# Expert stage as a straight list of 36 tiles, with GpSimd's scales for two tiles at once

**Trace summary.** The page is one execution under the profiler, slowest core; times in us unless marked ns, Lnnn a source line. Parts: engine busy times, 40 slices in busy tenths (PEclk is TensorE's granted clock), DMA queues, the critical chain, the costliest instruction groups (busy, mean ns, idle before and its releaser), DMA issues.

```text
span 684.3 us, 11204 instructions
## 1 busy us (share of the span) xinstructions
PE 559.5 (82%) x3285; PEld 462.2 (68%) x3294; DVE 404.4 (59%) x796; ACT 308.7 (45%) x626; POOL 205.2 (30%) x417
## 2 busy tenths in 40 slices
PE   1898999987456646656537999999999999999996
PEld 1797979786323323333315889988898889988895
DVE  2687888855957654677734464456534654456325
ACT  2646565654035655777722343435235422425122
POOL 2404050504068768767736101400050001000000
PEclk9999999996855797698956999999999999989998
DMA  7643627251600001021163330321215022121000
GB/s 239 194 171 87 206 77 229 85 159 46 192 12 20 9 0 32 24 98 63 69 219 123 114 123 1 83 103 63 93 40 128 17 77 77 38 85 61 32 1 32
DMA packets 28156, 60.23 MB, mean 88 GB/s; under 512 B 4627, under 2 KB 15253, under 8 KB 27989
## 3 DMA queue, kind: packets, MB, share of 16 engines
q1 hardware_dynamic: 25252, 52.07, 23.7%
q0 software_dynamic: 2176, 5.52, 3.2%
q10 hardware_dynamic: 688, 2.16, 0.9%
HBM read 53.96 MB, written 5.78 MB: 87 GB/s over the span
## 4 chain that ended last, share of the span: by engine, by line
PE 65%; POOL 13%; issue 8%; DVE 7%; ACT 3%; POOLq 1%; SPq 1%; DMA 1%; DVEq 0%; ACTq 0%
PE bank L755 20%; PE bank L729 13%; PE bank L561 8%; PE bank L736 6%; PE bank L533 6%; POOL xg L1789 3%; POOL mst L1836 3%; POOL mst L1832 2%; POOL mst L1834 1%; PE bank L782 1%; PE bank L765 1%; PE bank L506 1%; SPq L323 1%; PE bank L725 1%; PE bank L483 1%
## 5 line engine op out<-in xcount | busy, mean ns | idle before, releaser
L1605 DVE SCALAR_TENSOR_TENSOR ring_lo<-bank,ring_hi 128x512 fp32r<-128x512 f32 (+1 forms) x128 | 71.1, 556 | 114.5 <-ACT ring_hi L1116 114.4
L1116 ACT ACTIVATE ring_hi<-bank 128x512 fp32r<-128x512 f32 (+1 forms) x128 | 62.9, 492 | 149.1 <-PE bank L729 79.1
L755 PE MATMUL bank<-ring_hi,sw 128*128 128x512 f32 x256 | 91.9, 400 | 0.3 <-issue 0.3
L729 PE MATMUL bank<-x_hi,sw 128*128 128x512 f32 x240 | 87.8, 410 | 0.0
L755 PEld LDWEIGHTS bank<-ring_hi,sw 128*128 128x128 f32 x256 | 49.4, 193 | 12.5 <-issue 1.1
L1859 POOL TENSOR_TENSOR xs<-gat,bias_b 128x1024 f32<-128x1024 f32 (+1 forms) x4 | 9.6, 2394 | 158.4 <-DVE gat L1487 158.4
L729 PEld LDWEIGHTS bank<-x_hi,sw 128*128 128x128 f32 x240 | 47.0, 196 | 11.0
L1447 DVE SCALAR_TENSOR_TENSOR hf<-bank,mst,g_sb 128x512 f32<-128x512 f32 x36 | 27.0, 751 | 45.6 <-ACT g_sb L1032 45.6
L1552 DVE TENSOR_TENSOR tw_lo<-raw,tw_hi 128x1024 fp32r<-128x1024 f32 x32 | 39.1, 1223 | 21.7 <-ACT tw_hi L1093 21.7
L755 PE MATMUL bank<-ring_lo,sw 128*128 128x512 f32 x128 | 51.4, 401 | 0.0
L729 PE MATMUL bank<-x_lo,sw 128*128 128x512 f32 x120 | 48.9, 407 | 0.0
(11 more groups left out here) (285 smaller groups left out, 1508.3 us busy)
## 6 DMA issues: line engine op xcount, KB each, us to landing
raw<-in_wi SPq DMA_DIRECT2D x16, 512.0 KB, 3.6
raw<-in_wo SPq DMA_DIRECT2D x16, 512.0 KB, 4.2
w_raw<-in_gT SPq DMA_DIRECT2D x10, 512.0 KB, 4.5
w_odd<-in_gT SPq DMA_DIRECT2D x8, 512.0 KB, 4.7
raw<-in_sw SPq DMA_DIRECT2D x8, 512.0 KB, 3.9
b_raw<-in_b SPq DMA_DIRECT2D x7, 384.0 KB, 3.8
w_raw<-in_dT SPq DMA_DIRECT2D x5, 512.0 KB, 3.6
y_d<-ys SPq DMA_DIRECT2D x20, 128.0 KB, 1.7
```

What stands on the lines that cost most here:

```text
L729: last = mm(out[:, :], w[:, k, fs], x[:, k, :], start=m == 0, stop=m == len(seq) - 1)
L755: last = mm(out, w[:, f, ms], x[:, columns(st)], start=opens and t == 0, stop=f == KF - 1 and t == 2, skip_group_check=True)
L1116: fn(ring[st % 3][0][:, c], bank[HB[st % 3]][:, c], ACT.Relu).then_inc(q.h4h, 1)
L1605: stt(lo[:, c], bank[HB[st % 3]][:, c], 0.0, hi[:, c].bitcast(F32), ALU.max, ALU.subtract).then_inc(q.h4l, 1)
```

**Starting point.**

| what | value |
|---|---|
| time, median of 3 runs (lowest to highest) | 678.15 us (675.73 to 684.53) |
| profiled execution's own time, and its span | 686.0 us, 684.3 us |
| PE, DVE, ACT, POOL busy | 82%, 59%, 45%, 30% |
| granted TensorE clock, mean | 0.897 |

**Task.**

```python
def rmsnorm(x, eps):
    return x * jax.lax.rsqrt(jnp.mean(x * x, axis=-1, keepdims=True) + eps)
def activation_quant(x):
    scale = 127.0 / jnp.clip(jnp.max(jnp.abs(x), axis=-1, keepdims=True), 1e-05)
    return jnp.clip(jnp.round(x * scale), -128, 127) / scale
def bitlinear(x, w):        # xq: activation_quant(rmsnorm(x)); wq: -1, 0 or 1, times a scale
    ...
    return xq @ wq.T
def bit_mlp(x, gate_proj_w, down_proj_w):
    gate, y = jnp.split(bitlinear(x, gate_proj_w), 2, axis=-1)
    return bitlinear(jax.nn.silu(gate) * y, down_proj_w)
...
routed = routed + w_keep[:, None] * bit_mlp(x_flat, expert_gate_w[e], expert_down_w[e])
return (routed + shared_out).reshape(B, S, H)      # H = 256, I = 512
```

**Modification.** The loops of the stage become a straight list of 36 tiles on every engine. GpSimd computes scales for two tiles per pass (eight operations on 128x2), and the input scales of all shared tiles, or of five expert tiles, in one operation. The scaling with rounding moves from ScalarE to VectorE (one operation, float32 result); the hidden values are transposed in float32, and the constant is taken off when ScalarE evicts them to bf16. ScalarE writes the output of every second expert tile. Hidden buffers go from 5 to 6, `q_t` from 2 to 3, `g_sb` and `h_t` from 1 to 2. Gathers are issued in other portions: five ahead of the first scales.

```diff
+    SEQ = [("shared", t) for t in range(NT)] + [("expert", t) for t in range(ST)]
+    PIECES = {AT["expert", 2 * n + 7]: n for n in range(6)}
+    GATHERS = (5, 2, 2, 2, 1, 1, 1, 1, 1, 1, 1, 1, 1)
+    SCALES = {3: 0, 6: 1, 10: 2, 14: 3}
 # TensorE
+        turn_rows(0)
+        turn_rows(1)
+        for g in range(G + 6):
+            if 1 <= g < G - 1:
+                turn_rows(g + 1)
+            if g < G:
+                gate_up(g)              # need(pe, q.hmul, g - 1)
+            if 0 <= g - 5 < G:
+                turn_hidden(g - 5)
+            if 0 <= g - 6 < G:
+                mlp_down(g - 6)
-                    last = nc.tensor.transpose(bank_b[HT][:, k * P:(k + 1) * P], hq[:, jj, k * P:(k + 1) * P], id_b[:, :])
+                last = nc.tensor.transpose(bank[HT][:, k * P:(k + 1) * P], hf[:, g % NB, k * P:(k + 1) * P], id_f[:, :])
 # ScalarE
-                fn(hf[:, jj, :], hf[:, jj, :], ACT.Identity, scale=mst[:, jj, 6:7], bias=RND).then_inc(q.hq1, 1)
-                    cp(h_t[:, :, :].rearrange("p k c -> p (k c)"), src).then_inc(q.h_tc, 1)
+                fn(h_t[:, g % 2, :, :].rearrange("p k c -> p (k c)"), bank[HT][:, :], ACT.Identity, bias=MRND).then_inc(q.h_tc, 1)
+            fn(ys[:, t % TE, :], bank[DN][:, 0:D], ACT.Copy, scale=mst[:, 8, g % NB:g % NB + 1]).then_inc(q.y_ok, 1)
+        for g in range(G + 6):
+            if g < G:
+                silu(g)
+            if g in PIECES:
+                s_high(PIECES[g] // 2, PIECES[g] % 2)
+            if 0 <= g - 1 < G:
+                square(g - 1)
+            if 0 <= g - 6 < G and on_act(g - 6):
+                out_of(g - 6)
+            if 0 <= g - 5 < G:
+                hidden_turned(g - 5)
 # VectorE
-                ts(hq[:, jj, :], hf[:, jj, :], ROUND, None, ALU.subtract).then_inc(q.hq2, 1)
+        def hidden_round(g):
+            v.wait_ge(q.mch, 8 * (g // 2) + 7)
+            ts(hf[:, g % NB, :], hf[:, g % NB, :], mst[:, 7, g % NB:g % NB + 1], ROUND, ALU.mult, ALU.add).then_inc(q.hr, 1)
+        for g in range(G + 6):
+            ...
+            if g + 2 < G:
+                rows_turned(g + 2)
+            if 0 <= g - 6 < G and not on_act(g - 6):
+                out_of(g - 6)
+            if g < G:
+                hidden(g)
+            if 0 <= g - 3 < G:
+                hidden_round(g - 3)
 # GpSimd
-                tt(mst[:, jj, 2:3], flat(rows).bitcast(F32), scale_of(kd, jj, t, 0), ALU.mult).then_inc(q.msg, 1)
-                    ts(m, amax, r, 1e-5, ALU.mult, ALU.max).then_inc(q.mch, 1)
-                    ts(a_, r, rm, 127.0, ALU.mult, ALU.mult).then_inc(q.mch, 1)
+        def hidden_scales(k):
+            g, n = 2 * k, 8 * k
+            ...
+            hold(q.hsq, g + 2)
+            hold(q.hmax, g + 2)
+            ts(var, ssq, 1.0 / I, 1e-8, ALU.mult, ALU.add).then_inc(q.mch, 1)
+            hold(q.mch, n + 1)
+            tt(r, var, MHALF.broadcast_to([P, 2]), ALU.pow).then_inc(q.mch, 1)
+            hold(q.mch, n + 2)
+            tt(am, amax, r, ALU.mult).then_inc(q.mch, 1)
+            hold(q.mch, n + 3)
+            ts(m, am, 1e-5, None, ALU.max).then_inc(q.mch, 1)
+            hold(q.mch, n + 4)
+            tt(rm, m, MONE.broadcast_to([P, 2]), ALU.pow).then_inc(q.mch, 1)
+            hold(q.mch, n + 5)
+            tt(ra, r, rm, ALU.mult).then_inc(q.mch, 1)
+            hold(q.mch, n + 6)
+            hold(q.hr, g - NB + 2)
+            ts(a_, ra, 127.0, None, ALU.mult).then_inc(q.mch, 1)
+            hold(q.y_ok, g - NB + 2)
+            tt(od, m, by, ALU.mult).then_inc(q.mch, 1)
+        for k in range(G // 2):
+            if k < len(GATHERS):
+                gather(sum(GATHERS[:k]), GATHERS[k])
+            if k in SCALES:
+                tile_scales(SCALES[k])
+            hidden_scales(k)
```

More of the change, by code:

```diff
@@ L47 @@
 DUMP = NS
+NB = 6
 def need(eng, sem, value):
@@ L87, in _program @@
     m_lo = keep.put("m_lo", [P, KD, D], F32R)
-    consts = keep.put("consts", [P, 4], F32)
-    MHALF, MONE, I127, RND = (consts[:, k:k + 1] for k in range(4))
+    consts = keep.put("consts", [P, 5], F32)
+    MHALF, MONE, I127, RND, MRND = (consts[:, k:k + 1] for k in range(5))
     r1 = Area(keep.at)
@@ L167, in _program @@
     oh_c = rr.put("oh_c", [P, 2, NT, ST], F16)
-    inv = rr.put("inv", [P, ST], U32)
     fr = rr.put("fr", [P, KD, D], F32)
@@ L179, in _program @@
     r3 = Area(r3_at)
-    q_t = r3.put("q_t", [P, 2, KD, P], BF16)
+    q_t = r3.put("q_t", [P, 3, KD, P], BF16)
     q_ta = r3.put("q_ta", [P, KD, P], BF16)
     q_tb = r3.put("q_tb", [P, KD, P], BF16)
[L183 to L186, removed]
+    g_sb = r3.put("g_sb", [P, 2, I], F32)
+    hf = r3.put("hf", [P, NB, I], F32)
+    h_t = r3.put("h_t", [P, 2, KI, P], BF16)
     h_ta = r3.put("h_ta", [P, KI, P], BF16)
     h_tb = r3.put("h_tb", [P, KI, P], BF16)
-    mst = r3.put("mst", [P, TE, 12], F32)
+    mst = r3.put("mst", [P, 10, NB], F32)
     m_junk = r3.put("m_junk", [P, I], BF16)
+    inv = r3.put("inv", [P, ST], U32)
+    ms_s = r3.put("ms_s", [P, NT], F32)
+    ms_e = r3.put("ms_e", [P, ST], F32)
     top = Area(nc.sbuf_usable_end // 32 * 32 - 2 * 4096)
@@ L231, in _program @@
         route r_sub r_exp cnt_rd r_ps r_inv oh_ok oh_used built2 tsc rows_ok q_tp q_tc gu msg silu hmul hsq hmax
-        mch hq1 hq2 h_tp h_tc dn y_ok s_hi s_lo gix comb xb rows_in xt_ps x4h x4l hp inv_ok h4h h4l l2d ne_a
+        mch hr h_tp h_tc dn y_ok s_hi s_lo gix comb xb rows_in xt_ps x4h x4l hp inv_ok h4h h4l l2d ne_a
         ne_d thi tsp g1_ps gh_ok gt_ok g2_ps gch gexp e_g1 e_hid e_g2 e_gl e_exp e_mix e_rs e_zh e_zl e_f e_o pool_held sync_held zh zl f_ps f_ok o_out g1_in""".split()
@@ L268, in _program, with is_split, on_act, last_split @@
     UP = 2 * R + D
[L271 to L295, removed]
+    SEQ = [("shared", t) for t in range(NT)] + [("expert", t) for t in range(ST)]
+    G = len(SEQ)
+    AT = {tile: g for g, tile in enumerate(SEQ)}
+    PIECES = {AT["expert", 2 * n + 7]: n for n in range(6)}
+    GATHERS = (5, 2, 2, 2, 1, 1, 1, 1, 1, 1, 1, 1, 1)
+    SCALES = {3: 0, 6: 1, 10: 2, 14: 3}
+    def is_split(g):
+        kind, t = SEQ[g]
+        return kind == "expert" and t % TE == MID
+    def on_act(g):
+        kind, t = SEQ[g]
+        return kind == "expert" and t % 2 == 1
+    def last_split(g):
+        return max(n for n in range(g) if is_split(n))
     def flat(ap):
@@ L407, in s_load, with y_store @@
             sp.dma_start(raw[k][:, :], a["sw"][ds(m, 1), k].rearrange("a p f -> (a p) f")).then_inc(s_in[k], 16)
[L409 to L412, removed]
+        def y_store(t):
+            sp.wait_ge(q.y_ok, AT["expert", t] + 1)
+            sp.dma_start(y_d[P * t:P * (t + 1), :], ys[:, t % TE, :]).then_inc(y_out[t % TE], 16)
         sp.wait_ge(q.lg_sb, NT)
@@ L416, in _ @@
         s_load(0, 1)
[L417 to L426, removed]
+        for t in range(ST):
+            y_store(t)
+            for n in range(6):
+                if t == 2 * n + 1:
+                    s_load(n // 2 + 1, n % 2)
         sp.dma_start(g1_sb[:, :, :], a["g1"]).then_inc(q.g1_in, 16)
@@ L631, in _ @@
         last.then_inc(q.oh_used, 1)
-        def rows_of(kind, i, j, c):
-            if kind == "shared":
[L636 to L678, removed]
-                for n, (m, w, k) in enumerate(seq):
[L680 to L688, removed]
-                    last = nc.tensor.transpose(bank_b[HT][:, k * P:(k + 1) * P], hq[:, jj, k * P:(k + 1) * P], id_b[:, :])
-                last.then_inc(q.h_tp, 1)
@@ new lines, in rows_of, with weights, turn_rows @@
+        def rows_of(g, k):
+            kind, t = SEQ[g]
+            return (q_all if kind == "shared" else xg)[:, t, k * P:(k + 1) * P]
+        def weights(g):
+            kind, t = SEQ[g]
+            if kind == "shared":
+                return [(None, wq_s)]
+            e = 2 * (t // TE)
+            if t % TE == MID:
+                return [(0, wq[:, e, :]), (1, wq[:, e + 1, :])]
+            return [(None, wq[:, e + (1 if t % TE > MID else 0), :])]
+        def turn_rows(g):
+            kind, t = SEQ[g]
+            need(pe, q.q_tc, g)
+            if kind == "expert" and t % TE == 0:
+                pe.wait_ge(g_in[t // TE], 16 * TE)
+            for k in range(KD):
+                last = nc.tensor.transpose(bank_b[QT][:, k * P:(k + 1) * P], rows_of(g, k), id_b[:, :])
+            last.then_inc(q.q_tp, 1)
@@ new lines, in gate_up @@
+        def gate_up(g):
+            pe.wait_ge(q.q_tc, g + 1)
+            if SEQ[g] == ("expert", 0):
+                pe.wait_ge(q.w_out, WC * (E + 1))
+            need(pe, q.hmul, g - 1)
+            for out_bank, c0 in ((GB[g % 2], 0), (YB[g % 2], I)):
+                seq = [(m, w, k) for m, w in weights(g) for k in range(KD)]
+                for n, (m, w, k) in enumerate(seq):
+                    lhs = q_t[:, g % 3, k, :] if m is None else (q_ta, q_tb)[m][:, k, :]
+                    last = mm(bank[out_bank][:, :], lhs, w[:, k * 2 * I + c0:k * 2 * I + c0 + I],
```

(246 more changed lines are left out.)

**Estimate beforehand.** The prediction took GpSimd's chain of scales as the bound: 35 steps at 3.4 us, 119 us, replace 143.5, less about 2 us for a late first pair, so some 23 us gained: 655 us, range 640 to 669.

**After the run.** Change in run time: -7.6%.

| kernel | time, median | ratio to before, 95% interval |
|---|---|---|
| before | 680.21 us (675.73 to 684.53) | |
| after | 628.65 us (627.04 to 630.33) | 0.9243 (0.9172 to 0.9314) |

What follows compares the result with a forecast made beforehand.

Steps and rivals of the forecast that it cites:

- GpSimd's chain bounds the stage before: Stage of the old kernel: GpSimd's dependent scales and gathers set the pace, 143.5 us for 35 steps, 4.1 us a tile.
- A pass for two tiles would cost about 4.2 us: GpSimd's scales in the changed stage: one pass serves two tiles at 4.2 us a pair, 2.1 a tile.
- TensorE would need 3.2 us a tile and set the pace: Changed stage: TensorE rises from 2.7 to about 3.2 us a tile and shares the pace with VectorE.
- The stretch from which 2.7 us were read: Old kernel, 280 to 300 us: taken as about 4.9 tiles, with TensorE busy 13.31 us, 2.7 a tile.
- The 0.115 us more for a float32 transpose: TensorE's four hidden transposes per tile: from 0.243 to 0.358 us each, 0.5 us more a tile.
- VectorE would need 2.9 us a tile: Changed stage: VectorE swaps a 0.42 us subtraction for equal-priced rounding, gives away half the expert outputs, stays near 2.9 us.
- 3.4 us a tile, with slack for signals: Pace of the changed stage, TensorE and VectorE sharing it with little slack: 35 times 3.4, 119 us, for 143.5.
- About 2 us given back by a late first pair: Start of the changed stage: two tiles and five gathers precede the first pair's scales, losing about 2 us.
- Not faster, if VectorE were held up by a pair's scales and TensorE ran at a lowered clock: Rival for the stage: 4.1 us a tile and a late start, about 680 us; chances 0.19 within 2%, 0.05 slower.
- The range: Whole kernel's time after the change: 640 to 669 us around the predicted 655 us.

**Why the gain was twice the forecast.**

The main cause of the measured outcome: GpSimd's work per tile set the pace of the stage, 4.10 us a tile, and the change takes enough of it away that the stage runs at 2.66, with VectorE full and GpSimd close behind it. Over 35 steps that is 50 us, and the stage ended 49.8 us earlier (301.6 for 351.4 us).

How the 49.8 us divide, by the end of the stage in the traces, going step by step from the old kernel to the new: writing out the loops alone, 14.1 us (668.28 us in all); going on to the changed kernel with both GpSimd batchings undone, 5.0 (659.79 us); the input scales in five operations in place of 36, 9.2 (655.38 us); the scales of two tiles in one pass, 21.5 (628.65 us). The two batchings are 30.7 us. The order matters: with the batching in place, putting the rounding back on ScalarE cost 11.9 us (643.89 us), though the step that brings rounding, buffers, order and other gather portions to a kernel bound by GpSimd is worth 5.0. How these 5.0 divide stays open.

The forecast point by point:

- *GpSimd's chain bounds the stage before.* Right. Between 205 and 330 us of the old kernel GpSimd waited 0.7 us for ScalarE's results and 18.1 us for its own last operation. With the change in but the scales put back tile by tile, it had hardly a wait left and still needed 3.37 us a tile.
- *A pass for two tiles would cost about 4.2 us.* Too much: most take 3.2 to 3.6 us. A power on 128x2 takes 0.70 us for 0.56 on 128x1, and the other six operations 0.19 to 0.27 each. It cost the forecast nothing, since it had freed GpSimd already.
- *TensorE would need 3.2 us a tile and set the pace.* This step failed. TensorE was busy for 2.07 us a tile (70.23 us for 34 tiles). The stretch from which 2.7 us were read held 5.3 tiles and not 4.9: GpSimd's second power started at 281.72 and, five tiles later, at 300.66 us; that makes 2.5. The 0.115 us more for a float32 transpose were the difference of two means that mix stretches of 0.50 to 1.00 of the full clock. The medians of the old kernel (ns, in the middle), both from the upper level of 2.4 GHz, differ by 0.054 us:

```profile
L689 PE MATMUL bank<-id_b,hq x144: 217/219/314, 203.8 to 346.9; 128*128 128x128 bf16 x144
L707 PE MATMUL bank<-id_f,gat x32: 270/273/477, 357.6 to 580.6; 128*128 128x128 f32 x32
```

And the granted clock rose: between 200 and 220 us from 0.51, almost all at the lower level of 1.2 GHz, to 0.91, and in the next 20 from 0.74 to 1.00, all at 2.4 GHz. Why it rose stays open: TensorE was busier (13.80 and 17.55 us in 20, before 12.75 and 12.34), but with both GpSimd batchings undone the clock stood at 1.00 in the second of these stretches with 11.30 us busy. With two more transposes per tile the stage ended at 301.7 us instead of 301.6: TensorE had room.
- *VectorE would need 2.9 us a tile.* Too much again: 2.54 (86.38 us for 34 tiles). The stretch that it was read from, 2.8 us a tile at 5.3 tiles, held two of the six 1.22 us subtractions for the next weights, 0.46 us a tile; over the stage there is one in six tiles, 0.2.
- *3.4 us a tile, with slack for signals.* The mis-sized term of the sum: it measured 2.66, and 35 times the difference of 0.74 is 26 us, the whole miss (655 forecast, 628.65 measured). No slack was needed: VectorE was busy for 98% of the time between 200 and 280 us. With 0.20 us more of VectorE work per tile the stage ended 4.4 us later, out of 7.2 added, so VectorE counts over most of it. The added work did not count in the first three steps of two tiles; there two gathers stood ahead of each of GpSimd's passes, and GpSimd waited only 0.6 us for another engine. From 218 to 256 us both engines are near their limit: GpSimd waited 0.9 us for VectorE, and a pass and a gather fill the 4.7 us of two tiles. Behind 256 us the gathers are done, GpSimd waited 9.0 us for ScalarE's sums of squares, and VectorE was busy for 26.98 of 28.10 us.
- *About 2 us given back by a late first pair.* The first pair's second power started at 198.3 us, no later than that of the first tile before (198.6). The price came at the other end: from the last second power to the last landing it was 9.3 us before and 12.7 after, since two tiles are then still to be finished.
- *Not faster, if VectorE were held up by a pair's scales and TensorE ran at a lowered clock.* Neither came: VectorE waited 3.2 us in all for these scales, and the granted clock was 0.98 from the first second power to the last, after 0.79 before.
- *What the forecast left out.* The loops, 14.1 us with nothing else touched, and the input scales, 9.2, were no terms of the sum. They are part of what 4.10 us a tile consisted of; a sum by bounds (old pace for new pace) holds them without naming them, so the miss does not come from there.
- *The range.* It ended at 640 us, which is 3.0 us a tile, and no row stood for that end: VectorE's own operations for a tile in the old kernel, without the six subtractions, add up to about 2.6 (0.75, 0.69, 0.42, 0.48 and 0.28 us).

**What to carry to other kernels.**

Price the pace that comes after a bottleneck is removed from rows at one and the same granted clock, count the tiles that a stretch really holds, and take one-off work out of it before dividing. A chain of tiny dependent operations is paid per operation: two tiles in one pass cost 3.2 to 3.6 us where one cost 2.4, and loops written out gave back 14.1 us of a stage of 150. Judge a change inside one stage by the end of that stage in the trace, when the rest of the kernel varies by as much as the effect.
